# Cross-attention: who empties the small ring of banks, and what TensorE waits for before it fills them

## The chip, the cores and the metric

The kernel runs on one core of one Trainium2 chip. The metric is device time in microseconds (us) of one execution. All times below are us unless marked ns.

## The reference

One decoder layer on x of 8 batches x 256 tokens x 128: causal self-attention with rotary embedding, cross-attention, and a mixture of 8 experts of which each token takes 2. Before each part x is layer-normalised, and after it the part's result is added to x. The change touches the self-attention in one line and the cross-attention throughout. Cross-attention has 16 heads of 8 dimensions, 1601 context rows a batch, and a weight for each context row:

```python
Q, K, V = heads(norm(x) @ wq + bq), heads(ctx @ wk + bk), heads(ctx @ wv + bv)
scores  = einsum('bhqd,bhkd->bhqk', Q, K) / sqrt(8) + log(weights + 1e-20)[:, None, None, :]
attn    = softmax(scores, axis=-1)
x       = x + concat_heads(einsum('bhqk,bhkd->bhqd', attn, V)) @ wo + bo
```

## The kernel before

Stages follow one another: projections of the self-attention, self-attention (which also prepares the context's keys and values), cross-attention, experts. Nearly all waits are written by hand as semaphore waits (`wait_ge`), and each engine runs its own list in order.

**Cross-attention's work.** A batch is cut into 4 groups of 4 heads, and a group into 13 units of 128 context rows (the last has 65). The softmax needs each query's largest score ahead of the exponential, so a group's scores are computed twice. The first time they come with the queries on the partitions (`scores_rows`, L1238): 26 banks a group, 24 of 512 columns and 2 of 4x65. VectorE reduces each to row maxima (`row_max`, L1404). This runs two groups ahead. When a group is through, VectorE joins its maxima (`group_max`, L1415), GpSimd splits them into three bf16 parts (`split`, L1382), TensorE turns those (`turn_maxima`, L1256), and the result is copied out as `mrows` and sent by two DMAs into the rows of the query operand, so that the second computation subtracts the maximum by itself.

The second time the scores come with the context rows on the partitions (`scores_columns`, L1287): 4 matmuls a unit, into one half of the 4-bank tile S. ScalarE takes the exponential of that half into `probs`, and TensorE multiplies by the values (`values`, L1263; 8 matmuls in the records, in four column groups) into U, where a 9th value row of ones gives the sum for the softmax. At the end of a group ScalarE copies U to `ub` (`evacuate`, L1358).

**The ring.** Three PSUM banks, `ring`, are used in turn, for these jobs (`cross_ring`, L1118): "scores" (a bank of row scores, two a unit in most units and none in the last two groups of the last batch; in the first batch the units of the first group have three), "maxima" (the turned parts, in unit 9; in the first batch in 10, 8, 6 and 4 of its groups; in the last batch in unit 5 of the third group and in none of the fourth), "sums" (unit 3: the U of the group before, turned by TensorE), and once a batch, in its first group, "turn" (unit 5: the normalised result y, turned to yT) and "output" (unit 7: yT times wo). Each job has a running number, its use; bank use+1, use+2 are the next ones. TensorE fills a bank and raises `filled`; whoever empties it raises `drained`. In this kernel VectorE empties all of them, in order, so one counter is enough, and TensorE waits ahead of each bank for `drained >= use - 2`, which says that the job three uses back has been emptied. VectorE's part for sums is a reciprocal of the sum column and a multiply into y (`vector_sums`, L641), for the turn a copy (L654), for the output an addition to x (L660).

**TensorE's order in a unit u** (L1304 on): the columns' scores of u (`S`), the row scores of u (two banks; they lie on different halves of the array's rows, by `par`), the values of unit u-1, and then the unit's other ring job. In the last two groups of the last batch the columns' scores of u+1 are issued in place of those of u. The columns' scores wait for `exped`, that is for the exponential of u-2, whose half of S they overwrite; the values of u-2, issued before them on the same engine, have waited for the same exponential. Self-attention has the same wait at L874.

ScalarE's list has the 13 exponentials of a group and one copy of U. GpSimd's has the splits. SyncE issues the DMAs, and waits for `drained` ahead of the two with the maxima.

Of the kernel before, what the change touches and what calls it, by code (L numbers as in the profile page):

```python
# [36 lines left out]
P = 128  # L37
# [680 lines left out]
def self_attention_stage(nc, io, scr, ring, S4, U, x, v_all, bo, stacks, operands, mask, next_stacks,  # L718
                         ident, identb, context, queries):
    with ExitStack() as ctx:  # L720
# [31 lines left out]
        with nc.Block() as block:  # L752
# [65 lines left out]
            def _(pe):  # L818
# [46 lines left out]
                def batch(b, s, half, first, last):  # L865
                    n0, rb = b * SU, (SA + 1 + CH if first else SA + 1 + SRING - 3)
                    use, k = base(b, first), 0
                    for u in range(SU):
# [4 lines left out]
                        if not (first and u < 2):  # L873
                            pe.wait_ge(exped, n0 + u - 1)  # L874
# [269 lines left out]

def over_batches(batch):

    for b in range(B):
        batch(b, b == 0, b == B - 1)


def cross_attention_stage(nc, io, scr, ring, S4, U, x, stacks, ident, identb, context, queries,
                          next_norm, experts):
    with ExitStack() as ctx:
        def sb(name, shape, dt=F32):
# [13 lines left out]
        (w_in, set_up, filled, drained, maxed, scored, exped, valued, evac, normed, msplit) = sems(  # L1168
            nc, ctx, "x_w_in x_set_up x_ring_filled x_ring_drained x_maxed x_scored x_exped x_valued "
                     "x_evac x_normed x_msplit")  # L1170
# [21 lines left out]
        with nc.Block() as block:  # L1192

            @block.sync
            def _(sp):
# [7 lines left out]
                def maxima_rows(use, g):  # L1203
                    sp.wait_ge(drained, use + 1)
# [32 lines left out]
            def _(pe):  # L1237
                def scores_rows(use, r, g, a, wait):  # L1238

                    j, qt, c, par = cross_banks()[a]  # L1240
                    if wait:
                        pe.wait_ge(drained, use - 2)
# [13 lines left out]
                def turn_maxima(use, r, groups):  # L1256
                    pe.wait_ge(msplit, groups * 4)
                    pe.wait_ge(drained, use - 2)
                    pe.transpose(ring[r][:].bitcast(BF16)[0:2 * MC, 0:P],
                                 mparts[:].rearrange("p c m n -> p (c m n)"), identb[:])\  # L1260
                      .then_inc(filled, 1)

# [17 lines left out]
                for a in range(XA):  # L1280
                    scores_rows(a, a % 3, 0, a, a >= 3)
                turn_maxima(XA, XA % 3, 1)
                pe.wait_ge(load_in[1], 16 * NL)
                for a in cross_early():
                    scores_rows(XA + 1 + a, (XA + 1 + a) % 3, 1, a, True)

                def scores_columns(b, u, first):  # L1287
# [4 lines left out]
                    if not (first and u < 2):  # L1292
# [10 lines left out]
                def batch(b, first, last):  # L1303
                    use, k = base(b, first), 0  # L1304
                    for g in range(G):
                        for kt in range(KT):
# [5 lines left out]
                            for kind, a in jobs:  # L1312
                                if kind != "scores":
                                    break
# [4 lines left out]
                                scores_rows(use + k, (start_bank(first) + k) % 3, (g + ahead) % G, a, True)  # L1319
                                k += 1  # L1320
                            if tail and u + 1 < UNITS:
                                scores_columns(b, u + 1, first)
# [5 lines left out]
                            for kind, a in jobs:  # L1328
# [5 lines left out]
                                elif kind == "sums":  # L1334
                                    last_sums = use + k
                                    tensor_sums(pe, filled, evac, drained, use + k, ring[r],
                                                ub[(g - 1) % 2], b * G + g, ident)
                                elif kind == "turn":
                                    turned = use + k
                                    tensor_turn(pe, filled, drained, use + k, last_sums, a, ring[r], y,  # L1340
                                                ident)
                                else:
                                    tensor_output(pe, filled, drained, use + k, turned, a, ring[r],
                                                  yT, wo)
# [5 lines left out]
                tensor_sums(pe, filled, evac, drained, AFTER, ring[AFTER % 3],  # L1350
                            ub[(G - 1) % 2], NG, ident)
                n = AFTER + 1
                tensor_turn(pe, filled, drained, n, AFTER, range(TT), ring[n % 3], y, ident)
                tensor_output(pe, filled, drained, n + 1, n, range(TT), ring[(n + 1) % 3], yT, wo)

            @block.scalar
            def _(act):
# [5 lines left out]

                def batch(b, first, last):
                    for u in range(UNITS):
# [7 lines left out]
                        if kt == 0 and not (first and g == 0):  # L1373
                            evacuate((g - 1) % G, b * UNITS + u, None if first and g < 3 else b * G + g - 2)

                over_batches(batch)
                evacuate(G - 1, B * UNITS, NG - 2)
                norm_scalar_root(act, next_norm, EARLY_TILES)

            @block.gpsimd  # L1380
            def _(pool):
# [12 lines left out]

                pool.memset(zero[:], 0.0).then_inc(set_up, 1)
                pool.wait_ge(set_up, 1)
                split(0)
                split(1)
                with pool.Fori(2, NG) as group:
                    split(group)  # L1400

            @block.vector
            def _(dve):
# [11 lines left out]
                def group_max(uses, i):  # L1415

                    dve.wait_ge(drained, uses)
                    dve.tensor_reduce(nmax[:], pmax[i][:], AX.X, ALU.max, negate=True).then_inc(maxed, 1)  # L1418

                def maxima_out(use, r, last_slot, loads):  # L1420
                    dve.wait_ge(filled, use + 1)
                    if loads is not None:
                        dve.wait_ge(m_in[last_slot], loads * 32)
                    dve.tensor_copy(mrows[:], ring[r][:].bitcast(BF16)[0:2 * MC, 0:P])\
                       .then_inc(drained, 1)
# [4 lines left out]
                maxima_out(XA, XA % 3, 0, None)  # L1430
# [3 lines left out]
                def batch(b, first, last):  # L1434
                    use, k = base(b, first), 0
                    whole = None if first else 1
                    for g in range(G):
                        for kt in range(KT):
                            for kind, a in cross_ring(g, kt, first, last):
# [3 lines left out]
                                elif kind == "maxima":  # L1443
                                    maxima_out(use + k, r, g, b + 1)
                                elif kind == "sums":
                                    pg = (g - 1) % G
# [407 lines left out]
```

## Time and profile before

| what | value |
|---|---|
| median of 3 runs | 1005.9 (1002.69 to 1009.15) |
| the profiled execution | 1003.86, span 1002.1 |
| busy in the span: TensorE matmuls | 911.4 (91%) |
| VectorE | 805.9 (80%) |
| ScalarE | 585.3 (58%) |
| GpSimd | 190.6 (19%) |
| DMA bytes | 91.37 MB, mean 91 GB/s |
| first and last start of the cross-attention's row maxima | 275.2 and 804.5 |

How to read it: busy times are for the whole span, which has stages with different limits. A stretch's own busy times (the busy table by stretch) tell which engine is close to full there. In the timeline a row is one instruction or several of one kind that follow each other ("x2"); the first number is the start, the second the length from the first start to the last end, and a bracket at the end tells how long the engine had been idle and whose end is taken to have released it. PE is TensorE, PEld its weight loads, DVE VectorE, ACT ScalarE, POOL GpSimd. Instructions of one engine overlap a little, and the ends of matmuls are modelled.

### The profile page before, as it was taken

The numbers are of one execution on the slowest core, as the hardware profiler recorded it, in microseconds if no ns is written. First come the engines' busy times: TensorE is split into PE (matmuls) and PEld (weight loads), VectorE is DVE, ScalarE is ACT, GpSimd is POOL, SyncE is SP. The second block draws the span as 40 slices with busy tenths as digits, with TensorE's granted clock in tenths as the row PEclk, the third lists the DMA queues.
The fourth block names the chain that finished last, engine by engine and source line by source line (L and its number), as shares of the span: only waits on it lengthen the run. The fifth ranks groups of instructions, "written<-read, shape, count | busy, mean of one in ns | idle before, by whom it ended". The sixth has DMA issues, their size and how long they took to land. (4 is left out here: it accounts for less than half of the span.)

```text
span 1002.1 us, 22455 instructions
## 1 busy us (share of the span) xinstructions
PE 911.4 (91%) x8720; PEld 452.7 (45%) x8728; DVE 805.9 (80%) x1740; ACT 585.3 (58%) x681; POOL 190.6 (19%) x289
## 2 busy tenths in 40 slices
PE   1848999999389999999999999999999997999998
PEld 1424555555113333333333333333333325888887
DVE  7964878786399999999999999999999924755554
ACT  2414444445006777878878878788788795422221
POOL 8546344455500000000000000000000003200000
PEclk9979999999659999999999999999999996999999
DMA  5371877778832323242323232323233100000000
GB/s 164 126 201 31 240 239 260 251 244 262 246 123 84 59 49 74 48 76 48 75 48 75 58 65 58 65 59 65 57 65 66 18 3 1 1 12 1 10 10 10
DMA packets 60282, 91.37 MB, mean 91 GB/s; under 512 B 8865, under 2 KB 45217, under 8 KB 59801
## 3 DMA queue, kind: packets, MB, share of 16 engines
q1 hardware_dynamic: 60184, 90.04, 34.9%
q8 instruction: 66, 1.08, 0.5%
q14 instruction: 32, 0.25, 0.1%
HBM read 50.46 MB, written 37.98 MB: 88 GB/s over the span
## 5 line engine op out<-in xcount | busy, mean ns | idle before, releaser
L1371 ACT ACTIVATE x_probs<-S 128x1024 f32<-128x1024 f32 (+1 forms) x416 | 423.7, 1026 | 146.8 <-PE S L1298 135.6
L1408 DVE TENSOR_REDUCE x_pmax<-ring 128x1 f32<-128x512 f32 x768 | 476.3, 682 | 24.5 <-PE ring L1245 23.3
L1274 PE MATMUL U<-x_probs,x_v 128*9 128x256 f32 (+1 forms) x3328 | 258.4, 382 | 2.6 <-ACT x_u L1362 0.4
L1245 PE MATMUL ring<-x_k,x_q 51*128 51x512 bf16 x768 | 204.7, 394 | 18.5 <-PEq L752 9.6
L1298 PE MATMUL S<-x_q,x_k 54*128 54x256 bf16 (+1 forms) x1664 | 164.9, 276 | 0.6 <-ACT x_probs L1371 0.4
L1298 PEld LDWEIGHTS S<-x_q,x_k 54*128 54x128 bf16 (+1 forms) x1664 | 49.0, 96 | 159.8 <-issue 114.5
L1245 PEld LDWEIGHTS ring<-x_k,x_q 51*128 51x128 bf16 x768 | 63.9, 94 | 86.4 <-DVE x_pmax L1408 55.0
L1385 POOL TENSOR_TENSOR x_mparts<-x_nmax,x_zero 128x8 bf16<-128x8 f32 x32 | 6.4, 200 | 504.3 <-DVE x_nmax L1418 504.3
L956 ACT ACTIVATE s_probs<-S 128x1024 f32<-128x1024 f32 x64 | 51.7, 811 | 83.4 <-PE S L882 82.3
L1630 ACT ACTIVATE e_silu<-S 128x512 f32<-128x512 f32 x64 | 38.3, 599 | 100.6 <-PE S L1565 100.6
L1274 PEld LDWEIGHTS U<-x_probs,x_v 128*9 128x9 f32 (+1 forms) x3328 | 50.3, 88 | 101.5 <-issue 75.3
L1026 DVE TENSOR_REDUCE s_nmax<-ring 128x2 f32<-128x512 f32 (+1 forms) x96 | 59.7, 684 | 12.2 <-PE ring L832 8.2
L1678 DVE TENSOR_TENSOR e_hid<-S,e_silu 128x512 f32<-128x512 f32 x64 | 44.1, 691 | 24.6 <-PE S L1565 21.8
L1587 PEld LDWEIGHTS ring<-e_wd,e_hid 128*128 128x128 f32 x512 | 61.9, 191 | 2.4
L1587 PE MATMUL ring<-e_wd,e_hid 128*128 128x128 f32 x512 | 62.1, 275 | 0.0
L1565 PE MATMUL S<-e_x_part,e_wg_part 128*128 (+1 forms) x192 | 58.0, 411 | 1.3 <-DVE e_hid L1678 1.3
L1724 DVE SCALAR_TENSOR_TENSOR e_res<-ring,e_r_cw,e_res 128x128 f32 (+1 forms) x112 | 31.8, 345 | 32.6 <-PE ring L1587 32.3
L1565 PE MATMUL S<-e_x_part,e_wu_part 128*128 (+1 forms) x192 | 54.6, 393 | 0.0
L1565 PEld LDWEIGHTS S<-e_x_part,e_wu_part 128*128 128x128 f32 x192 | 36.5, 190 | 8.0
L1565 PEld LDWEIGHTS S<-e_x_part,e_wg_part 128*128 128x128 f32 x192 | 34.4, 193 | 7.3 <-DVE e_hid L1678 1.9
L186 POOL TENSOR_TENSOR c_rest<-c_keys,c_k 128x1601 f32<-128x1601 f32 x8 | 25.8, 3222 | 51.5 <-ACT c_k L176 51.5
L164 DVE TENSOR_TENSOR c_v<-ring,c_bv 128x128 f32<-128x128 f32 (+1 forms) x128 | 25.0, 257 | 11.7 <-PE ring L146 11.6
(179 smaller groups left out, 954.1 us busy)
## 6 DMA issues: line engine op xcount, KB each, us to landing
scr_ks<-c_k SPq DMA_DIRECT2D x48, 400.2 KB, 7.4
x_k<-scr_ks SPq DMA_DIRECT2D x64, 300.2 KB
scr_v<-c_v SPq DMA_DIRECT2D x8, 936.0 KB, 9.3
x_v<-scr_v SPq DMA_DIRECT2D x32, 234.0 KB, 4.8
c_ctx<-in_ctxT SPq DMA_DIRECT2D x8, 800.5 KB, 6.1
e_wd<-scr_ks_self SPq DMA_DIRECT2D x8, 384.0 KB, 4.6
scr_qs<-xn SPq DMA_DIRECT2D x48, 64.0 KB, 4.1
x_q<-scr_qs SPq DMA_DIRECT2D x64, 48.0 KB
```

The lines of the kernel that those rows point to most:

```text
L956: act.activation(probs[:, u % 4, :, 0:w], S[:, u % 2, :, 0:w], ACT.Exp)\
L1026: dve.tensor_reduce(out, ring[r][:].rearrange("p (n k) -> p n k", n=cnt), AX.X, ALU.max, negate=True).then_inc(drained, 1)
L1245: pe.matmul(ring[r][:], qb[g][rows, j, qt * P:(qt + 1) * P], kb[g][rows, j, RW * c:RW * (c + 1)], start=True, stop=True)\
L1274: mm = pe.matmul(U[32 * t:32 * t + VW, 0:T], vv[g][0:m, kt, t, :], probs[0:m, (g * KT + kt) % 4, par, j * T:(j + 1) * T], start=(kt == 0), ...
L1298: mm = pe.matmul(S[0:m, u % 2, par, j * T:(j + 1) * T], kb[g][rows, j, kt * P:kt * P + m], qb[g][rows, j, :], start=True, stop=True)
L1371: act.activation(probs[0:m, u % 4, :, :], S[0:m, u % 2, :, :], ACT.Exp)\
L1408: dve.tensor_reduce(pmax[i][:, par, TT * j + qt, c:c + 1], ring[r][:], AX.X, ALU.max).then_inc(drained, 1)
L1565: mm = pe.matmul(out, stationary(i), moving(j), start=(n == 0), stop=(n == len(PAIRS) - 1))
L1587: mm = pe.matmul(yb[e % 2][:, t * D:(t + 1) * D], hid[(FT * e + f) % 4][:, t * P:(t + 1) * P], wd[:, e, f, :], start=(f == 0), stop=(f == ...
L1630: act.activation(act_out[k % 2][:], gate[k % 2], ACT.Silu).then_inc(silued, 1)
L1678: dve.tensor_tensor(hid[k % 4][:], upb[k % 2], act_out[k % 2][:], ALU.mult)\
L1724: dve.scalar_tensor_tensor(out=res[:, one, :].rearrange("p t d -> p (t d)"), in0=yb[e % 2][:, t * D:(t + 1) * D], scalar=r["cw"][:, one, e ...
```

## The change

It has four parts. (1) TensorE's wait on `exped` ahead of the columns' scores is left out in both attentions, but for the last two groups, where scores are issued a unit ahead. (2) In cross-attention the maxima, the sums and the turn are emptied by ScalarE (`copy_out`), in its list right behind the exponential of the same unit; their counter is `copied`. For the sums ScalarE copies the bank to `ub`, and GpSimd makes the reciprocal (a power of -1) and the multiply (`normalise`). The output stays on VectorE. (3) As banks now come free by two counters, a table (`DRAINS`) tells for each use which counter, and which count, says that it is empty. (4) Of the two row scores of a unit, the first waits for both its own bank and the bank of the second, and the second doesn't wait (`wait` is `use + 1` for the first, `None` for the second). Where a unit has three, the third waits for its own bank. The prologue's row scores keep a wait each.

```diff
-                        if not (first and u < 2):
-                            pe.wait_ge(exped, n0 + u - 1)
...
+def cross_drains():
+    kinds = ["scores"] * XA + ["maxima"] + ["scores"] * EARLY
...
+                kinds += [kind for kind, a in cross_ring(g, kt, b == 0, b == B - 1)]
+    counts, drains = [0, 0], []
+    for kind in kinds + ["sums", "turn", "output"]:
+        i = int(kind in ("maxima", "sums", "turn"))
+        counts[i] += 1
+        drains.append((i, counts[i]))
+    return drains
...
+def wait_drained(eng, sems, use):
+    i, count = DRAINS[use]
+    eng.wait_ge(sems[i], count)
...
                 def scores_rows(use, r, g, a, wait):
-                    if wait:
-                        pe.wait_ge(drained, use - 2)
+                    if wait is not None:
+                        if wait > use:
+                            wait_drained(pe, both, use - 3)
+                        wait_drained(pe, both, wait - 3)
...
+                def sums(use, r, groups, u):
+                    pe.wait_ge(evac, groups)
+                    wait_drained(pe, both, use - 3)
...
+                def turn(use, r, groups):
+                    pe.wait_ge(normed, groups)
+                    wait_drained(pe, both, use - 3)
...
-                def scores_columns(b, u, first):
+                def scores_columns(b, u, first, ahead=False):
-                    if not (first and u < 2):
+                    if ahead:
                         pe.wait_ge(exped, b * UNITS + u - 1)
...
-                            for kind, a in jobs:
-                                if kind != "scores":
-                                    break
+                            rows = sum(kind == "scores" for kind, a in jobs)
+                            for n, (kind, a) in enumerate(jobs[:rows]):
...
-                                scores_rows(use + k, (start_bank(first) + k) % 3, (g + ahead) % G, a, True)
+                                wait = None if n % 2 else use + k + int(n + 1 < rows)
+                                scores_rows(use + k, (start_bank(first) + k) % 3, (g + ahead) % G, a, wait)
...
+                def copy_out(kind, use, r, g, loads, i):
+                    act.wait_ge(filled, use + 1)
+                    if kind == "maxima":
+                        if loads is not None:
+                            act.wait_ge(m_in[g], loads * 32)
+                        act.copy(mrows[:], ring[r][:].bitcast(BF16)[0:2 * MC, 0:P]).then_inc(copied, 1)
+                    elif kind == "sums":
+                        act.copy(ub[i][:], ring[r][:, 0:T]).then_inc(copied, 1)
+                    else:
+                        act.copy(yT[:].rearrange("p t q -> p (t q)"), ring[r][:, 0:T]).then_inc(copied, 1)
...
+                def normalise(use, n, g):
+                    part = ub[g % 2][:].rearrange("p (q h c) -> p q h c", q=TT, h=4)
+                    wait_drained(pool, both, use)
+                    pool.tensor_tensor(rec[g % 2][:], part[:, :, :, DK], inverse[:], ALU.pow)\
+                        .then_inc(inverted, 1)
+                    pool.wait_ge(inverted, n + 1)
+                    pool.tensor_tensor(
+                        y[:, :, 4 * DK * g:4 * DK * (g + 1)].rearrange("p q (h d) -> p q h d", h=4),
+                        part[:, :, :, 0:DK], rec[g % 2][:].unsqueeze(3).broadcast_to([P, TT, 4, DK]),
+                        ALU.mult).then_inc(normed, 1)
...
-                elif kind == "sums":
-                    vector_sums(dve, filled, normed, drained, use + k, b * G + g - 1,
-                                pg, ring[r], rec[pg % 2], y)
-                elif kind == "turn":
-                    vector_turn(dve, filled, drained, use + k, a, ring[r], yT)
```

## Rows read from the trace of the kernel before

**Rows 1.** Busy table: stretch, its length, busy us by engine (instructions), clock, DMA.

```profile
486.35:502.70 16.35, 16.05 (x191) 5.69 (x191) 15.84 (x31) 13.47 (x15) 0.80 (x4) 1.00 0.31 62
```

**Rows 2.** Timeline, plain unit: start us, length us, engine, line, operation.

```profile
482.64 1.28 DVE L1408 TENSOR_REDUCE x_pmax<-ring 128x1 f32<-128x512 f32 x2
```

**Rows 3.** Timeline around a group's sums.

```profile
477.98 0.68 DVE L1408 TENSOR_REDUCE x_pmax<-ring 128x1 f32<-128x512 f32 x1
...
478.72 0.09 PEld L1245 LDWEIGHTS ring<-x_k,x_q 51*128 51x128 bf16 x1 [0.34 <-DVE x_pmax L1408]
...
478.96 0.68 DVE L1408 TENSOR_REDUCE x_pmax<-ring 128x1 f32<-128x512 f32 x1
```

**Rows 4.** Timeline around a group's maxima job.

```profile
485.62 0.69 DVE L1408 TENSOR_REDUCE x_pmax<-ring 128x1 f32<-128x512 f32 x1
...
485.77 0.39 PE L1245 MATMUL ring<-x_k,x_q 51*128 51x512 bf16 x1
...
486.35 0.67 DVE L1408 TENSOR_REDUCE x_pmax<-ring 128x1 f32<-128x512 f32 x1
...
486.36 0.09 PEld L1245 LDWEIGHTS ring<-x_k,x_q 51*128 51x128 bf16 x1 [0.51 <-DVE x_pmax L1408]
```

**Rows 5.** Timeline from the maxima job to the next group's first unit.

```profile
487.24 0.39 PE L1298 MATMUL S<-x_q,x_k 54*128 54x256 bf16 x4
...
487.46 0.38 PE L1245 MATMUL ring<-x_k,x_q 51*128 51x512 bf16 x2
...
487.88 0.69 DVE L1408 TENSOR_REDUCE x_pmax<-ring 128x1 f32<-128x512 f32 x1 [0.27 <-PE ring L1245]
...
488.33 0.41 PE L1298 MATMUL S<-x_q,x_k 54*65 54x256 bf16 x4
...
488.57 0.35 PE L1251 MATMUL ring<-x_k,x_q 51*128 51x65 bf16 x8
...
489.40 0.39 PE L1298 MATMUL S<-x_q,x_k 54*128 54x256 bf16 x4
...
490.05 0.69 DVE L1408 TENSOR_REDUCE x_pmax<-ring 128x1 f32<-128x512 f32 x1 [0.21 <-PE ring L1245]
```

**Rows 6.** Timeline around a batch's turn and output, VectorE.

```profile
514.14 0.42 DVE L656 COPY x_yT<-ring 128x256 f32<-128x256 f32 x1
...
514.47 2.61 DVE L1408 TENSOR_REDUCE x_pmax<-ring 128x1 f32<-128x512 f32 x4
...
517.00 0.42 DVE L666 TENSOR_TENSOR x<-ring,x 128x256 f32<-128x256 f32 x1
...
517.53 2.48 DVE L1408 TENSOR_REDUCE x_pmax<-ring 128x1 f32<-128x512 f32 x4
```

**Rows 7.** Groups by line, whole trace; columns as in the page's part 5.

```profile
L1411 DVE TENSOR_REDUCE x_pmax<-ring 128x4 f32<-128x260 f32 x64 | 24.3, 421 | 0.0
...
L1362 ACT COPY x_u<-U 128x256 f32<-128x256 f32 x32 | 11.8, 368 | 1.0 <-PE U L1274 1.0
```

**Rows 8.** Timeline of the last group.

```profile
819.80 11.07 ACT L1371 ACTIVATE x_probs<-S 128x1024 f32<-128x1024 f32 x12
...
822.67 0.44 PE L617 MATMUL ring<-ident,x_u 128*128 128x128 f32 x2
```

**Rows 9.** Timeline of the stage's end.

```profile
832.51 0.21 DVE L645 RECIPROCAL x_rec<-ring 128x8 f32<-128x8 f32 x1 [8.89 <-PE ring L617]
...
833.03 0.44 PE L628 MATMUL ring<-ident,x_y 128*128 128x128 f32 x2 [0.56 <-DVE x_y L647]
```

**Rows 10.** Groups by line, GpSimd.

```profile
L443 POOL TENSOR_TENSOR xn<-xnT 128x256 bf16<-128x256 f32 x8 | 5.8, 723 | 3.9 <-DVE xnT L414 3.9
...
L435 POOL TENSOR_TENSOR q_rstd<-q_var,q_power 128x2 f32<-128x2 f32 x8 | 5.6, 704 | 0.6
...
L433 POOL TENSOR_TENSOR q_var<-q_meanvar,q_eps 128x2 f32<-128x2 f32 x8 | 1.6, 194 | 12.4 <-DVE q_meanvar L399 12.4
```

**Rows 11.** Busy table by stretch, the stage's prologue.

```profile
250.00:300.00 50.00, 29.99 (x118) 9.07 (x121) 30.85 (x71) 4.27 (x6) 15.47 (x24) 0.59 0.64 184
```

More of the change, by code:

```diff
@@ L1203, in maxima_rows @@
                 def maxima_rows(use, g):
-                    sp.wait_ge(drained, use + 1)
+                    wait_drained(sp, both, use)
                     for par in range(2):
@@ L1280, in _ @@
                 for a in range(XA):
-                    scores_rows(a, a % 3, 0, a, a >= 3)
+                    scores_rows(a, a % 3, 0, a, a if a >= 3 else None)
                 turn_maxima(XA, XA % 3, 1)
@@ L1349, in _ @@
                 values(B * UNITS - 1, G - 1, KT - 1, None, B - 1)
[L1350 to L1354, printed above, removed]
+                sums(AFTER, AFTER % 3, NG, ub[(G - 1) % 2])
+                turn(AFTER + 1, (AFTER + 1) % 3, NG)
+                output(AFTER + 2, (AFTER + 2) % 3, AFTER + 1)
             @block.scalar
@@ L1374, in batch @@
                             evacuate((g - 1) % G, b * UNITS + u, None if first and g < 3 else b * G + g - 2)
+                        for kind, a in cross_ring(g, kt, first, last):
+                            if kind in ("maxima", "sums", "turn"):
+                                copy_out(kind, use + k, (start_bank(first) + k) % 3, g, b + 1, (g - 1) % 2)
+                            k += 1
                 over_batches(batch)
                 evacuate(G - 1, B * UNITS, NG - 2)
+                copy_out("sums", AFTER, AFTER % 3, 0, None, (G - 1) % 2)
+                copy_out("turn", AFTER + 1, (AFTER + 1) % 3, 0, None, None)
                 norm_scalar_root(act, next_norm, EARLY_TILES)
@@ L1393, in split, with batch @@
                         .then_inc(msplit, 1)
+                def normalise(use, n, g):
[8 more added lines that the diff above has]
+                        ALU.mult).then_inc(normed, 1)
                 pool.memset(zero[:], 0.0).then_inc(set_up, 1)
-                pool.wait_ge(set_up, 1)
+                pool.memset(inverse[:], -1.0).then_inc(set_up, 1)
+                pool.wait_ge(set_up, 2)
                 split(0)
-                split(1)
-                with pool.Fori(2, NG) as group:
-                    split(group)
+                def batch(b, first, last):
+                    use, k = base(b, first), 0
+                    for g in range(G):
+                        for kt in range(KT):
+                            for kind, a in cross_ring(g, kt, first, last):
+                                if kind == "sums":
+                                    normalise(use + k, b * G + g - 1, (g - 1) % G)
+                                if kind == "scores" and a[0] == XA - 1:
+                                    split(b * G + g + a[1])
+                                k += 1
+                over_batches(batch)
+                normalise(AFTER, NG - 1, G - 1)
             @block.vector
@@ L1415, in group_max @@
                 def group_max(uses, i):
-                    dve.wait_ge(drained, uses)
+                    dve.wait_ge(drained, vector_drains(uses))
                     dve.tensor_reduce(nmax[:], pmax[i][:], AX.X, ALU.max, negate=True).then_inc(maxed, 1)
[L1420 to L1425, printed above, removed]
                 for a in range(XA):
```

62 lines of the change are left out of this document (37 added, 25 removed).

## The prediction

> **What bounds the kernel now.** I first read the busy table by stretch, for one group of 13 units in the middle of cross-attention, which is most of the kernel: in 16.35 us VectorE is busy 15.84 (97%), ScalarE 13.47 (82%); TensorE reads 16.05, but its ends are modelled, so it needs another look [rows 1]. The timeline gives it. In a plain unit VectorE reduces two banks. Two reductions take 1.28 where one takes 0.68, so they start 0.60 apart, and a unit costs it 1.20 [rows 2]. TensorE, where nothing holds it, needs 1.08: its matmuls for S (SC from here on) start at 487.24, 488.33 and 489.40 [rows 5]. So VectorE bounds the plain units, with 0.12 of slack behind it. It starves in two places only, 0.27 after the maxima job and 0.21 after the short banks of 4x65 columns [rows 5]. ScalarE comes third.
>
> **What leaves VectorE.** Per group the sums (reciprocal and multiply): they stand between reduction starts at 477.98 and 478.96, 0.98 where 0.60 is plain, so 0.38 [rows 3]. The maxima copy: between 485.62 and 486.35, 0.73, so 0.13 [rows 4]. Per batch the turn copy: it starts at 514.14, 0.60 behind a reduction, and the next starts at 514.47, so 0.33 [rows 6]. Were that all, a group would gain 0.51.
>
> **The pair's wait.** The ring has three banks. Call the foreign job's use s; the next pair is s+1, s+2. Before, s+1 waits for s-2 alone, so TensorE fills it at 485.77 while VectorE still reduces s-1, and VectorE takes it at 486.35 [rows 4]. After, the pair's one wait is for use+1, so s+1 waits for s-1 too. When VectorE ends s-1, bank s belongs to another engine and s+1 isn't even issued: VectorE is empty by construction. From start to start it then needs: s-1 until the load that it releases, 0.74 (477.98 to 478.72, [rows 3], and 485.62 to 486.36, [rows 4]), and load to reduction 0.43 (an unstalled matmul starts 487.46, VectorE follows at 487.88, 0.42 [rows 5], and 0.01 from load to matmul). Sum 1.17.
> At the sums 1.17 stands against 0.98: **+0.19**.
> At the maxima 1.17 stands against 0.73, +0.44, but part of that was lost already, so I walk it. s+1 starts 486.79, s+2 487.39, s+3 could at 487.99. The pair of s+3 needs s+1 drained: load 487.53, ready 487.96. So 487.99 against 487.88: +0.11, the old starvation gone. The pair of short banks needs s+3: 487.99 + 0.74 = 488.73, against 488.57. From there TensorE's own 1.08 leads, and the reduction that began at 490.05 is as late as that pair: **+0.16** [rows 5]. The shift reaches the next group through ScalarE's copy of U, queued behind an exponential that hangs on the same SC.
> So a group gains nothing and loses 0.35. At the turn 1.17 stands against 0.93: +0.24. At the output, which stays on VectorE, its own 0.42 of work covers the fill: 1.17 against 1.13 (0.60 + 517.00 to 517.53, [rows 6]); I count nothing, and without that cover it would be 0.2 as at the sums.
>
> **Plain pairs.** Both rows now start where the second did, side by side on two row halves of the array, and the second ends no later. What falls is the head start of the first: ready 0.74 + 0.43 = 1.17 after the start of a reduction, wanted after 1.20. I cost it at nothing; its cover is this 0.03.
>
> **The redundant wait.** SC at 488.33 stands behind one wait, at 489.40 (first of a group) behind two; they come 1.09 and 1.07 after the one before [rows 5]. A satisfied wait shows no cost. Between 0 and the rounding of 0.01 for 416 units, in TensorE's slack at that: 0.
>
> **What ScalarE takes.** 0.37 for the sums and for a turn (its 128x256 copy of U, [rows 7]), for the maxima at most the same and at least VectorE's 0.13; I take 0.3. In the middle groups that adds 0.7 to 13.5 of 16.4 and nobody waits: at the sums the next exponential hangs on an SC that TensorE issues after the sums themselves. If that cover is gone, both add up to 0.7 a group. SyncE's wait for the maxima copy ends earlier, and its two DMAs with it: hidden before, hidden after.
> In the last two groups there are no reductions, and exponentials run back to back, 12 in 11.07, 0.91 apart [rows 8]. Exponential 4 began at 822.5; the sums' matmuls start at 822.67 and fill by 823.1. A copy queued ahead of exponential 4 ends at 823.5, and it starts there: +0.9, for two sums; the one maxima copy finds its bank filled: +0.35. **+2.2**.
>
> **GpSimd.** Power of -1 on 128x8: the only power row is 128x2, 0.70, where an add of that size takes 0.19 [rows 10]. By elements it would be 0.19 + 4 x 0.51 = 2.2; I take 0.70, the same operation. Multiply on 128x64: between 0.19 (128x2) and 0.72 (128x256), by elements 0.32. Queued behind it are a group's four small splits, 9 units away. The turn waits for it, two units and the sums' own matmuls later, 2.8 after the sums start. Bank filled 0.44, copy 0.37, power, multiply and handovers of 0.06: 2.0, or 3.5 at the upper end; then TensorE stalls 0.6 seven times.
> The end of the stage: reciprocal at 832.51 to turn at 833.03, 0.52 [rows 9]. After: copy 0.37, power 0.70, multiply 0.32, handovers 0.17: 1.56. The turn copy saves 0.05. **+1.0**, at most +2.5. ScalarE's square root moves behind the turn copy, beside TensorE's output and VectorE's addition: hidden, but late next.
>
> **Sum.** The maxima 30 times (four groups in batches 0 to 6, two in the last) x 0.16 = 4.8, the sums 29 times x 0.19 = 5.5, the first batch's units of three rows counted like the others. Turn 7 x 0.24 = 1.7. Tail 2.2, end 1.0. Together +15.2 on this execution's own 1003.9 (span 1002.1 and 1.8 around it): 1019.1. The median of the three runs, 1005.9, lies 2.0 above it; to be held against such a median it is **1021**.
>
> **A rule against it.** In the stretch of the prologue, where TensorE fills one bank per reduction and is busy 30 of 50 us, its granted clock is 0.59 [rows 11]; in the middle group it is 1.00 [rows 1]. The Trainium skill, "TensorE: Matmul & The Clock Gate", section "A second HAM failure mode: psum-queue depth-cycling", says that cycling through PSUM banks with small idles at bf16 N=512 can make the clock swing. The trace so far speaks for no swing, since the changed TensorE idles only 0.4 more in 16.4. As a rival it is this: at half clock a unit takes about 2 us in place of 1.2, some 380 units, so over 1200. Chance 0.02.
>
> **Rivals.**
> A, *the 0.03 is not there.* If a pair released as one comes 0.06 later than a lone row, each of some 10 plain pairs in 30 groups costs 0.03, and each of 66 forced gaps 0.06: +13, so 1033. For it: the margin is a twentieth of a reduction. Against: each piece of the 1.17 is read from a row. 0.15.
> B, *both old starvations vanish.* Then a group costs 0.19 + 0.44 - 0.27 - 0.21 = 0.15: 4.5 + 1.7 + 3.2 = 9.4, so 1013. Against it: TensorE's 1.08 is slower than two short reductions of 0.42 [rows 7], whatever came before. 0.15.
> C, *faster.* The place is s+1: if VectorE still finds it filled on leaving s-1, 29 x 0.38, 30 x 0.13 and 7 x 0.33 go and 3.2 comes back: 1003.9 - 14.4 = 989. It decides where the forced 1.17 would be under the mean of 0.98 and 0.73, 0.86. For it: VectorE leads 97% of the time. Against: the drain that releases s+1 is the one that VectorE has just ended. 0.08.
>
> **How the numbers follow.** The forecast has 0.60 and reaches from 1010 (the starvations half recovered) to 1025 (power at its upper end, 1.5 + 4.2 more). The range takes in B and A: 1009 to 1034. About 1% is what a measurement here can tell from no change. Faster is C, 0.08. Within are B and 0.05 of the forecast's low end, 0.20. Slower are the rest, 0.72.
>
> **What would show it.** Reduction starts 1.17 apart around sums, maxima and turn, with VectorE waiting on TensorE's row matmuls at each of these 66; plain units still 1.20; a middle group 16.7; the matmuls of a pair starting together; in the tail an exponential held 0.9 after unit 3. Plain units of 1.22 or more would be A; a middle group under 16.35 would mean that the pair's wait isn't what I take it for, and C.

## The result

The changed kernel takes **1037.5 us** (1034.4 to 1039.1, four runs) against 1005.6 (1002.7 to 1009.2, four runs), a ratio of 1.031 with a 95% interval of 1.028 to 1.033. It is slower, as forecast, but by 31.9 and not by 15, and lies 3.5 above the upper end of the range. The profiled execution took 1036.98, span 1035.2, 33.1 more than the one before.

Two marks cut these 33.1. The last VectorE statistics of batch 6, just behind the last row maxima, start at 805.77 before and 834.21 after: the stretch with reductions takes **28.4** more. From there to the next stage's first aggregate it was 30.23 (to 836.00) and is 34.88 (to 869.09): **4.7** more.

**One group.** The busy table by stretch (length, then busy us and instructions of PE, PEld, DVE, ACT, POOL, then clock and DMA), for the changed kernel's middle group and for the whole middle:

```profile
489.34:506.59 17.25, 16.49 (x195) 5.09 (x199) 15.82 (x27) 14.02 (x17) 2.73 (x7) 1.00 0.32 62
300.00:800.00 500.00, 474.16 (x5404) 147.94 (x5396) 456.64 (x792) 393.45 (x453) 74.77 (x167) 0.99 0.30 59
```

17.25 stands against 16.35 [rows 1]. VectorE shows nearly the same busy time though it has lost the sums' and the maxima's work: a reduction reads 0.68 whether the next one starts 0.60 or 0.62 behind it, so the small waits of the plain units count as busy. ScalarE has its copies, 14.02 against 13.47, and GpSimd its power, and neither is near full. The clock is 1.00, so no swing. VectorE's timeline of the same group:

```profile
489.34 7.53 DVE L1499 TENSOR_REDUCE x_pmax<-ring 128x1 f32<-128x512 f32 x12 [0.56 <-PE ring L1275]
497.44 2.54 DVE L1499 TENSOR_REDUCE x_pmax<-ring 128x1 f32<-128x512 f32 x4 [0.56 <-PE ring L1275]
499.89 0.76 DVE L1502 TENSOR_REDUCE x_pmax<-ring 128x4 f32<-128x260 f32 x2
500.96 0.69 DVE L1499 TENSOR_REDUCE x_pmax<-ring 128x1 f32<-128x512 f32 x1 [0.31 <-PE ring L1275]
...
501.66 4.38 DVE L1499 TENSOR_REDUCE x_pmax<-ring 128x1 f32<-128x512 f32 x7
506.59 0.69 DVE L1499 TENSOR_REDUCE x_pmax<-ring 128x1 f32<-128x512 f32 x1 [0.56 <-PE ring L1275]
```

Two holes of 0.56 a group show, one where the maxima job stands (497.44) and one where the sums stand (506.59), both ended by TensorE's row matmuls; the hole behind the short banks is 0.31, where it was 0.21. In 300 to 800 VectorE waits so 92 times, 43.2 in all; it was 52 times and 13.0. The reduction ahead of the maxima's hole starts at 496.20, so its start to the next is 1.24, where [rows 4] had 0.73. At the sums it is 1.24 too, where [rows 3] had 0.98. And the twelve reductions of six plain units take 7.53, of which each costs (7.53 - 0.68) / 11 = **0.623**, not the 0.60 of [rows 2].

TensorE's weight loads around the maxima's hole show who was late:

```profile
495.75 0.09 PEld L1289 LDWEIGHTS ring<-identb,x_mparts 128*24 128x24 bf16 x1
496.09 0.11 PEld L1350 LDWEIGHTS S<-x_q,x_k 54*128 54x128 bf16 x4 [0.25 <-issue]
497.00 0.12 PEld L1275 LDWEIGHTS ring<-x_k,x_q 51*128 51x128 bf16 x2 [0.80 <-DVE x_pmax L1499]
```

Both rows of the pair load together (x2 in 0.12), held 0.80 by VectorE's reduction. That one started at 496.20, so its load comes 0.80 later, where [rows 4] gave 0.74 (485.62 to 486.36). The load to VectorE's next start is 0.44.

**GpSimd, ScalarE** (groups by line, columns as in the page's part 5):

```profile
L1466 POOL TENSOR_TENSOR x_rec<-x_u,x_inverse 128x8 f32<-128x8 f32 x32 | 52.3, 1635 | 111.2 <-ACT x_u L1418 111.2
L1469 POOL TENSOR_TENSOR x_y<-x_u,x_rec 128x64 f32<-128x64 f32 x32 | 9.4, 294 | 2.5
...
L1418 ACT COPY x_u<-ring 128x256 f32<-128x256 f32 x32 | 11.9, 372 | 9.5 <-PE ring L1298 9.4
L1416 ACT COPY x_mrows<-ring 24x128 bf16<-24x128 bf16 x32 | 8.1, 254 | 38.6 <-PE ring L1289 38.6
```

The power on 128x8 takes 1.64, not 0.70. Inside the stage nobody waits for it. At its end everybody does:

```profile
862.90 0.37 ACT L1418 COPY x_u<-ring 128x256 f32<-128x256 f32 x1 [0.53 <-PE ring L1298]
863.35 1.63 POOL L1466 TENSOR_TENSOR x_rec<-x_u,x_inverse 128x8 f32<-128x8 f32 x1 [8.20 <-ACT x_u L1418]
865.07 0.29 POOL L1469 TENSOR_TENSOR x_y<-x_u,x_rec 128x64 f32<-128x64 f32 x1
...
865.41 0.69 PE L1305 MATMUL ring<-ident,x_y 128*128 128x128 f32 x2 [2.55 <-POOL x_y L1469]
866.14 0.37 ACT L1420 COPY x_yT<-ring 128x256 f32<-128x256 f32 x1 [2.86 <-PE ring L1305]
...
866.57 1.23 PE L1312 MATMUL ring<-x_wo,x_yT 128*128 128x128 f32 x4 [0.46 <-ACT x_yT L1420]
867.83 0.42 DVE L666 TENSOR_TENSOR x<-ring,x 128x256 f32<-128x256 f32 x1 [32.01 <-PE ring L1312]
```

The sums' bank is full at 862.90 and the turn starts at 865.41: 2.51, where [rows 9] had 0.52. A second loss stands behind it. TensorE comes back at the lower of its two clock levels: the turn's two matmuls take 0.69, against 0.44 in [rows 9], the output's four 1.23, against 0.71 for the same four in the middle of the stage. The busy table gives the clock of the two stretches from turn to output, before and after:

```profile
833.03:834.70 1.67, 1.15 (x6) 0.72 (x6) 0.42 (x1) 0.56 (x2) 0.00 (x0) 1.00 0.00 0
```
```profile
865.41:867.80 2.39, 1.91 (x6) 1.22 (x6) 0.00 (x0) 1.64 (x2) 0.00 (x0) 0.50 0.00 0
```

### The profile page after: what moved, and what is told of

It is laid out like the page before. It is cut to its first block and busy times, and to the rows that moved or that the text cites. A ratio compares the mean times of both kernels' runs of the same rounds, so it can differ in the third digit from the quotient of the medians.

```text
span 1035.2 us, 22637 instructions
## 1 busy us (share of the span) xinstructions
PE 921.7 (89%) x8720; PEld 433.9 (42%) x8728; DVE 800.4 (77%) x1636; ACT 605.7 (59%) x753; POOL 252.4 (24%) x354
## 5 line engine op out<-in xcount | busy, mean ns | idle before, releaser
L1499 DVE TENSOR_REDUCE x_pmax<-ring 128x1 f32<-128x512 f32 x768 | 483.9, 685 | 59.4 <-PE ring L1275 59.3
L1275 PE MATMUL ring<-x_k,x_q 51*128 51x512 bf16 x768 | 166.1, 393 | 39.0 <-DVE x_pmax L1499 27.3
L1275 PEld LDWEIGHTS ring<-x_k,x_q 51*128 51x128 bf16 x768 | 49.1, 93 | 135.8 <-DVE x_pmax L1499 108.6
L1466 POOL TENSOR_TENSOR x_rec<-x_u,x_inverse 128x8 f32<-128x8 f32 x32 | 52.3, 1635 | 111.2 <-ACT x_u L1418 111.2
L1796 DVE SCALAR_TENSOR_TENSOR e_res<-ring,e_r_cw,e_res 128x128 f32 (+1 forms) x112 | 31.5, 344 | 31.9 <-PE ring L1659 31.9
```

The costliest lines, as they stand in the source:

```text
L1275: pe.matmul(ring[r][:], qb[g][rows, j, qt * P:(qt + 1) * P], kb[g][rows, j, RW * c:RW * (c + 1)], start=True, stop=True)\
L1466: pool.tensor_tensor(rec[g % 2][:], part[:, :, :, DK], inverse[:], ALU.pow)\
L1499: dve.tensor_reduce(pmax[i][:, par, TT * j + qt, c:c + 1], ring[r][:], AX.X, ALU.max).then_inc(drained, 1)
```

## The experiments

The theory after the result: the hole that the pair's wait forces costs what was forecast, and on top of it the pair is released later than a lone row, which also eats the 0.03 in every plain unit. The cause to be tested: `scores_rows` now writes **two** waits ahead of one matmul, and a matmul carries one. The other becomes an instruction of its own on TensorE's list. In the built program TensorE has 317 such wait instructions before and 647 after, all stages together. The wait written first rides on the matmul, the one written second stands alone ahead of it: here that is the one for the newer count, the wait which really blocks.

**Its own wait for each row.** The changed kernel, with

```diff
-                                wait = None if n % 2 else use + k + int(n + 1 < rows)
+                                wait = use + k
```

> The changed kernel with one edit: every row-score bank again has a wait of its own, for the job three uses back. Theory 1 (the pair's wait leaves the ring unfilled when VectorE leaves the bank before a foreign job) and theory 2 (the pair's two waits make a wait that stands as an instruction of its own, and TensorE's load comes 0.11 after the reduction's end instead of 0.05) both say that nearly all of the loss goes: middle group 16.1 to 16.4 (sums gap 0.84, maxima gap 0.60 and starvation after it 0.4), load 0.05 after the reduction, and a time of 1003 to 1008, since the last batch and the stage's end keep their 4.7. Rival 3 (ScalarE's and GpSimd's drains themselves hold TensorE or VectorE up): stays above 1020.

Measured: 1010.1 (1009.3 to 1011.3), ratio 1.005 (1.003 to 1.007). That is above the 1003 to 1008 that were expected, though the group came out as expected. 27 of the 32 us were the pair's wait, and the 4.4 that are left above before are about what the tail and the end cost (4.7). The more telling half is that no gain comes out: VectorE is rid of 0.51 of work a group, and the middle group is 16.35, as before to the hundredth.

```profile
476.83:493.18 16.35, 16.13 (x194) 5.69 (x191) 15.49 (x28) 13.88 (x17) 2.73 (x6) 1.00 0.34 63
```
```profile
476.83 13.10 DVE L1499 TENSOR_REDUCE x_pmax<-ring 128x1 f32<-128x512 f32 x21
490.31 1.29 DVE L1499 TENSOR_REDUCE x_pmax<-ring 128x1 f32<-128x512 f32 x2 [0.38 <-PE ring L1275]
```

The 0.38 of idle ahead of the second row stands two reductions behind the maxima job, where it was 0.27 [rows 5]: what VectorE no longer does, it waits. At the sums the same holds, hidden in the run of 21: from the last reduction ahead of the job to the third behind it there are 2.25 (480.42 to 482.67), and 2.26 in the kernel before (477.98 to 480.24).

**The pair alone, put on the kernel before**, in two forms. With the wait for the newer count alone (one counter, so it says both):

```diff
-                        pe.wait_ge(drained, use - 2)
+                        pe.wait_ge(drained, wait - 2)
```

and with both waits, as the changed kernel writes them:

```diff
+                        if wait > use:
+                            pe.wait_ge(drained, use - 2)
                         pe.wait_ge(drained, wait - 2)
```

> The kernel before with the pair's wait alone: the first row of a pair waits for both banks by the one counter, the second does not wait; VectorE still empties everything. Theory 1: the gaps around sums and maxima are 1.17 here too, since VectorE's own small drain fits into them, so a group costs 0.35 more: middle group 16.7, time 1016 to 1019. Rival (only a foreign drain leaves VectorE empty): 16.35 and 1005 to 1007.

> The kernel before with the pair's wait, and with the older count waited for too, as the change does it; VectorE still empties everything. Theory 2 (the newer wait then stands as an instruction of its own and releases the load 0.06 later): load 0.11 to 0.12 after the reduction, plain units 1.24 instead of 1.20, middle group 17.0 to 17.1 where the pair's wait alone gave 16.58, time 1027 to 1030. Rival (the lateness came with the drains on other engines): as the pair's wait alone, 1013 to 1016.

Measured: 1014.5 (1012.4 to 1016.4), 1.009 (1.007 to 1.011); and 1033.8 (1032.6 to 1034.4), 1.027 (1.025 to 1.030). Both expectations were off, the first too high by 1.5, the second too low by nearly 4. The timelines of VectorE, first the one wait, then the two:

```profile
484.95 7.27 DVE L1408 TENSOR_REDUCE x_pmax<-ring 128x1 f32<-128x512 f32 x12
492.14 0.20 DVE L1424 COPY x_mrows<-ring 24x128 bf16<-24x128 bf16 x1
492.70 2.48 DVE L1408 TENSOR_REDUCE x_pmax<-ring 128x1 f32<-128x512 f32 x4 [0.36 <-PE ring L1245]
...
501.53 0.69 DVE L1408 TENSOR_REDUCE x_pmax<-ring 128x1 f32<-128x512 f32 x1
```
```profile
489.28 7.53 DVE L1410 TENSOR_REDUCE x_pmax<-ring 128x1 f32<-128x512 f32 x12 [0.18 <-PE ring L1247]
496.73 0.20 DVE L1426 COPY x_mrows<-ring 24x128 bf16<-24x128 bf16 x1
497.37 2.54 DVE L1410 TENSOR_REDUCE x_pmax<-ring 128x1 f32<-128x512 f32 x4 [0.44 <-PE ring L1247]
...
506.53 0.69 DVE L1410 TENSOR_REDUCE x_pmax<-ring 128x1 f32<-128x512 f32 x1 [0.18 <-PE ring L1247]
```

With one wait a group is 501.53 - 484.95 = 16.58, the plain reductions stay at 0.60 (12 in 7.27), and the gap at the maxima is 492.70 - 491.54 = 1.16 (491.54 is the copy's start less 0.60). With two, a group is 17.25, the same as in the changed kernel, and the twelve take 7.53. The added wait is for the older count, which the newer one implies, so it never holds TensorE up by itself; with it a group costs 0.67 more. What else sets the changed kernel apart from this one in the middle, the drains' move to ScalarE and GpSimd and the redundant waits left out, is worth 0.00 there.

**The older wait left out, or the two swapped**, on the changed kernel:

```diff
-                        if wait > use:
+                        if wait > use and DRAINS[use - 3][0] != DRAINS[wait - 3][0]:
```
```diff
-                        if wait > use:
-                            wait_drained(pe, both, use - 3)
                         wait_drained(pe, both, wait - 3)
+                        if wait > use:
+                            wait_drained(pe, both, use - 3)
```

> The changed kernel with one edit: where both banks of a pair come free by the same counter, only the later count is waited for (it implies the earlier). Theory 2: the wait is attached to the matmul again, the load comes 0.05 after the reduction, forced gaps are 1.17 to 1.19 instead of 1.25, plain units 1.20 instead of 1.24, a middle group 16.7 to 16.8 instead of 17.25, time about 1021. Rival (what costs is that both rows start together, or that the first lost its head start): plain units stay at 1.24, time 1034 to 1037.

> The changed kernel with the same two waits in the other order, the newer one first, so that the older, long satisfied count is the one that stands as an instruction of its own and the newer one stays on the matmul. Theory 2 in its exact form (it matters which wait stands alone, not how many there are): as with the newest wait alone, 1020 to 1023. Rival (two waits cost by their number): 1036 to 1038.

Measured: 1021.3 (1020.3 to 1023.6), 1.017 (1.015 to 1.019), a group of 16.68, as expected; and 1019.4 (1018.0 to 1021.3), 1.013 (1.010 to 1.015), a group of 16.57:

```profile
486.12:502.69 16.57, 15.84 (x195) 4.75 (x193) 15.39 (x27) 13.96 (x17) 2.74 (x7) 1.00 0.33 64
```
```profile
486.12 7.27 DVE L1499 TENSOR_REDUCE x_pmax<-ring 128x1 f32<-128x512 f32 x12 [0.48 <-PE ring L1275]
493.87 2.48 DVE L1499 TENSOR_REDUCE x_pmax<-ring 128x1 f32<-128x512 f32 x4 [0.48 <-PE ring L1275]
```

Swapped, the kernel has as many instructions as the changed one and waits for the same two counts, and is 18 faster: 12 reductions in 7.27, holes of 0.48, a group as long as with one wait (16.58). So it isn't the number of waits or the length of TensorE's list. It is **which wait stands alone**. Where the blocking one is its own instruction, the matmul behind it starts some 0.07 later (0.80 from reduction to load, against 0.73 in the kernel with one wait: 491.54 to 492.27). Leaving the older wait out is no better than swapping, since it stays where the two counts are on different counters. The Trainium skill, "Perfetto Trace Analysis", section "Identifying Dependency Chains", says that an instruction which waits for several engines may have EventSemaphore instructions with the further conditions put ahead of it; the built program here agrees, and has them for two counts of one engine as well. What the blocking one costs is the 0.07.

**The redundant wait alone**, taken from the kernel before in both attentions:

> The kernel before without TensorE's waits for the exponential ahead of the columns' scores (kept for the last two groups). All theories: nothing, 1004.5 to 1006.5, since a satisfied wait shows no cost and TensorE has slack. Rival (each wait costs TensorE some 0.05 that reaches VectorE): 995 or less.

Measured: 1005.6 (ten runs, 1001.9 to 1007.1), 0.9995 (0.998 to 1.001). No difference is seen.

**The end on VectorE again.** The kernel with a wait for each row, its final sums and turn emptied as before:

> The kernel with a wait for each row bank (1010.1), and in addition the last sums and turn of the stage emptied by VectorE as before. If the 1.64 of GpSimd's power and its handovers are what the stage's end lost: 2.5 to 2.9 less, 1007.4. Rival (the loss is all in the exponentials held back in the last two groups): no less than 1009.5.

Measured: 1007.3 (ten runs, 1005.7 to 1010.5), 1.002 (1.000 to 1.004), 2.9 less than with the end moved. The two ratios' intervals overlap, so the profiled executions tell more: from the last sums' matmuls to the next stage's aggregate the changed kernel takes 6.66, the kernel with a wait for each row 6.23, this one 4.43, and before 3.97. So the move of the end is worth 1.8 here. The 0.46 that this kernel still has above before is the output's four matmuls, at the lower clock although the end is VectorE's again:

```profile
837.51 1.17 PE L1312 MATMUL ring<-x_wo,x_yT 128*128 128x128 f32 x4 [0.52 <-DVE x_yT L656]
```

**Fewer foreign jobs, not lighter ones.** Why is the 0.51 worth nothing? A foreign job takes a bank out of the ring's round. Call it s: from the start of reduction s-1 to that of s+3 there is 485.62 to 487.88 = 2.26 in [rows 4, 5], against 1.80 for three plain reductions, and in the kernel with a wait for each row 488.06 to 490.31 = 2.25 (its load at 488.80 less 0.74), with or without VectorE's 0.13. The rows of before give it as a sum: 0.74 from s-1 to the load of s+2 (486.36), 1.10 of TensorE's unit from there to the next row matmuls (487.46), 0.42 to VectorE (487.88). If the step is a matter of banks and of TensorE's order, it pays to drop jobs. The kernel before, with the maxima turned into unused columns of the sums' bank (unit 3) and copied from there by VectorE:

```diff
-    if kt == (10 - 2 * g if first else 9 if busy else 5) and not (last and g == G - 1):
+    if kt == (10 - 2 * g if first else 3 if busy else 5) and not (last and g == G - 1):
...
-        jobs.append(("sums", 0))
+        if jobs and jobs[-1][0] == "maxima":
+            jobs[-1] = ("sums", 1)
+        else:
+            jobs.append(("sums", 0))
```

(The banks' numbers then follow the use, `(use + k) % 3`, as a batch's uses are no multiple of three.)

> The kernel before, with the maxima of a group turned into unused columns of the sums' bank at unit 3 (outside the first batch and the last batch's third group), so that a group puts one foreign job into the ring instead of two; VectorE does the same work as before. Theory 4 (a foreign job costs the ring 2.26 from one reduction to the third after it instead of 1.80, whoever empties it, since the second row waits for the reduction before and TensorE's next unit comes 1.1 later): a middle group 15.9 to 16.1, time 993 to 998. Rival (VectorE's own work is the bound, so the number of jobs doesn't matter): 16.35 and 1005.

Measured: **993.9** (991.8 to 994.5), 0.987 (0.984 to 0.990), the fastest of all. VectorE's timeline of one group:

```profile
478.16 9.64 DVE L1418 TENSOR_REDUCE x_pmax<-ring 128x1 f32<-128x512 f32 x16
...
488.68 0.69 DVE L1418 TENSOR_REDUCE x_pmax<-ring 128x1 f32<-128x512 f32 x1 [0.21 <-PE ring L1247]
...
493.56 0.20 DVE L645 RECIPROCAL x_rec<-ring 128x8 f32<-128x8 f32 x1
493.80 0.22 DVE L647 TENSOR_TENSOR x_y<-ring,x_rec 128x64 f32<-128x64 f32 x1
493.94 0.20 DVE L1461 COPY x_mrows<-ring 24x128 bf16<-24x128 bf16 x1
494.07 1.27 DVE L1418 TENSOR_REDUCE x_pmax<-ring 128x1 f32<-128x512 f32 x2
```

A group is 494.07 - 478.16 = 15.91, with the same work on VectorE as before; the hole of 0.27 is gone and the one behind the short banks (0.21) stays. The edit also moves the maxima from unit 9 to unit 3, and no run moves them without merging, so that share isn't told apart; the 0.44 a group is what one job fewer was expected to give (2.26 - 1.80 = 0.46).

**That kernel with the job's copies on ScalarE and its normalising on GpSimd**, a wait for each row, the end on VectorE:

> Takes the kernel in which the maxima are transposed into unused columns of the sums' bank (993.9 us, group 15.91) and moves both copies and the normalisation of that one job to ScalarE and GpSimd, each row of scores with a wait of its own, the stage's end left on VectorE. It takes the two 0.21 us and the 0.43 us of VectorE's work per group that the first change took from it (about 0.5 us a group). Theory (a foreign job costs its round through the three banks, whoever drains it): the group stays at 15.8 to 16.0 us and the time at 992 to 996. Rival (VectorE's work is the bound once the waits are each row's own): group 15.4, some 31 groups x 0.5 = 15 us less, 979.

Measured: 995.3 (993.6 to 998.1), 0.991 (0.989 to 0.993). Groups of 15.97 and 15.88, so as with VectorE's copies, though VectorE has half a microsecond less to do:

```profile
477.06 9.85 DVE L1510 TENSOR_REDUCE x_pmax<-ring 128x1 f32<-128x512 f32 x16 [0.18 <-PE ring L1277]
...
492.94 7.46 DVE L1510 TENSOR_REDUCE x_pmax<-ring 128x1 f32<-128x512 f32 x12 [0.18 <-PE ring L1277]
```

It waits 0.18 at the job, and its sixteen reductions take 9.85 where they took 9.64. The step around the job is 2.25 again (492.08 to 494.33).

**TensorE's order.** The last question was whether a chain on TensorE holds that half microsecond: the second row behind a foreign job waits 0.51 for VectorE (its load at 486.36, [rows 4]), and the values and the next columns of scores stand behind it. Three kernels issue this row after the values (outside the first batch):

```diff
+                            late = rows == 2 and foreign and not first
+                            foreign = len(jobs) > rows
+                            for kind, a in jobs[:rows - late]:
...
+                            if late:
+                                a, ahead = jobs[1][1]
+                                scores_rows(use + k, (start_bank(first) + k) % 3, (g + ahead) % G, a, True)
+                                k += 1
```

> The kernel before, where in the unit after a unit with a foreign job (sums, maxima, turn, output) TensorE issues the unit's second row of scores after the probabilities-times-values work, and not before it. Theory (the 2.26 us that a foreign job takes between two plain reductions are a chain: that second row waits for VectorE, and the values and the next columns of scores, 1.1 us, stand behind it): taking the values out from behind it shortens the step to about 1.8 us at both jobs of a group; by the row that TensorE's stall there shows, 0.2 to 0.45 us less a group, time 992 to 999. Rival (the order of TensorE's work is not what bounds, the ring's three banks are): 1005, or up to 10 us more, because the late row finds VectorE idle.

> The kernel with the maxima in the sums' bank (993.9 us), with the same late second row in the unit after the one foreign job that is left. Theory of the chain: half of what the late row gives the kernel before, 0.1 to 0.25 us a group, 986 to 991. Rival: 994 or more.

> Both together: the merged job copied by ScalarE, rows with waits of their own, and the late second row. If the chain on TensorE is what hides the relief of VectorE, this is where the relief shows: 0.3 to 0.5 us a group under the merged kernel, 980 to 986. If not, as the kernel with VectorE's copies and the late row, within 2 us.

Measured: on the kernel before 1002.0 (1000.0 to 1002.9), 0.996 (0.995 to 0.998), groups of 16.26 and 16.17; on the merged kernel 998.1 (995.6 to 1001.1), 0.994 (0.992 to 0.996), a group of 16.08; on the one with its copies on ScalarE 998.8 (998.7 to 999.5), 0.994 (0.993 to 0.996), a group of 15.96, and 17.35 for the group with turn and output, where it was 16.94. The first gained 3.3, about half of the least that was expected of it, the other two lost where a gain was expected. TensorE's loads in the first of them, then VectorE in the second, show why:

```profile
486.84 0.09 PEld L1245 LDWEIGHTS ring<-x_k,x_q 51*128 51x128 bf16 x1 [0.17 <-DVE x_pmax L1414]
487.16 0.12 PEld L1274 LDWEIGHTS U<-x_probs,x_v 128*9 128x9 f32 x8 [0.23 <-issue]
487.71 0.09 PEld L1245 LDWEIGHTS ring<-x_k,x_q 51*128 51x128 bf16 x1 [0.43 <-DVE x_mrows L1430]
```
```profile
494.27 0.67 DVE L1424 TENSOR_REDUCE x_pmax<-ring 128x1 f32<-128x512 f32 x1
495.02 0.69 DVE L1424 TENSOR_REDUCE x_pmax<-ring 128x1 f32<-128x512 f32 x1
```

The stall on TensorE is gone, but the row is loaded at 487.71, behind all of the values, 0.55 after their first load. In the merged kernel VectorE starts on it 0.75 after the reduction before it (494.27 to 495.02), 0.15 late. The chain was half of the story at best. That each row that goes later costs about what the stall did is a reading of these lines, no run shows it by itself. What sets 15.9 once VectorE has half a microsecond to spare stays **open**; the merged kernel with VectorE's own copies is the best seen.

## Why the prediction was off

By its own steps:

- **What leaves VectorE brings nothing.** Right in its number, but by luck: the reason was another than it gave. It let the 0.51 go under because of the pair's wait ("were that all, a group would gain 0.51"); with a wait for each row that was all, and a group was 16.35. The 97% of VectorE was read as the bound, but round a foreign job another bound stands close under it, and of the 0.51 nothing lay on the path. Rival C, which lived on it, had no ground: with a wait for each row the kernel took 1010, not 989.
- **The forced hole.** The mechanism was right at every place: holes ended by the row matmuls at maxima, sums and turn. Its size of 1.17 holds for a pair with one wait (1.16). In the changed kernel it is 1.24, and 1.24 at the turn as well (525.69 to 526.93; the first is the last start of the run of four that begins at 523.84, its start and length less one reduction's 0.69). The walk behind the maxima was right in kind, the old hole of 0.27 is gone, and gave +0.16 and +0.19, 0.35 a group; with one wait the runs show 16.58 - 16.35 = 0.23, since a starvation of 0.08 that followed the sums goes too (12 reductions in 7.27, not 7.35).
- **Plain pairs at nothing. This is the step that failed.** The text named the cover, 0.03 between ready (1.17) and wanted (1.20), and chose to trust it. Ready is 0.80 + 0.44 = 1.24, and a unit takes 1.245. The runs put the second wait at 0.67 a group (17.25 against 16.58), over 30 groups 20. The miss is 17.9 (33.1 against 15.2): these 20, less the 3.6 by which the holes were forecast too dear (the point above, 0.12 x 30), and 1.7 more at the end. Rival A had the place and the kind of price (a pair released 0.06 later, +13, 1033), with a chance of 0.15, and took it for a matter of two rows at once. It is one of instructions. The prediction looked at two waits ahead of a matmul in one place, the columns' scores of a group's first unit (489.40, [rows 5]), both satisfied and free. Before has them elsewhere too, for the sums (`evac` and `drained`) and the maxima (the splits and `drained`), but the rows that it read show none of which the blocking one stands alone; the diff does, with `wait_drained` twice ahead of one matmul. The redundant wait was given a bound from both sides, this one none.
- **Output at nothing.** Its cover of 0.42 was too short: 528.79 to 530.03 is 1.24 against 1.13, +0.11 seven times.
- **The redundant wait at nothing.** Right, 0.9995.
- **ScalarE.** Right. No wait in the middle, and in the tail the exponential behind the sums' copy starts 1.79 after the one before it (851.17 to 852.96), so 0.88 late where 0.9 was said. Tail +1.95, forecast +2.2.
- **GpSimd and the end.** +2.7 against +1.0. The power was taken at 0.70 with 2.2 as the upper end; 1.64 lies between, nearer to the count of elements. That is +0.94. The rest, 0.7, is the clock: 0.50 from turn to output, that is 1.2 GHz. The prediction read the clock in the middle, where it was right to expect no swing (1.00), and not at the end of the stage. That the 2.5 of idle TensorE brought it down isn't shown. In the kernel with a wait for each row the turn's two matmuls stand behind the same idle and run at 1.00; with the end on VectorE again, the idles are 0.56 and 0.52, and the output still ran at 0.54 (its 1.17 above).

```profile
839.43 0.44 PE L1305 MATMUL ring<-ident,x_y 128*128 128x128 f32 x2 [2.55 <-POOL x_y L1469]
```

The Trainium skill, "Advanced Engine Details and Errata", section "Clock Domains", says that the clock of TensorE's array is gated to 1.2 GHz when it is idle; the trace agrees in part: the clock does fall to 0.50 where the stage runs out of work, but between 863 and 865, with TensorE idle, it still reads 1.00.

The sum as measured: a batch of four groups, from one join of the maxima to the fourth behind it, takes 66.49 before (474.30 to 540.79) and 70.18 after (484.32 to 554.50), 3.7 more, the turn's group included. Seven and a half batches make 27.7 of the 28.4; tail 2.0 and end 2.7.

Some of the prediction's sums are slightly off, and none changes its outcome: rival C's terms give 14.0, not 14.4; GpSimd at its upper end would stall the turn by 0.7, not 0.6; and rivals B and C are counted from 1003.9, so against a median of 1005.9 they are 2 higher, while A on top of 1021 is 1034.

## What to carry to other kernels

Count the waits ahead of one instruction: where there are two, look in the built program which of them rides on the instruction, and see to it that it is the one that blocks; here that order alone was worth 18 us. An engine that is busy 97% of a stretch isn't the bound for every part of its work: ask of the very instructions that are to go whether the next one could have started without them. In this ring of three banks each job that doesn't belong to the main stream cost some 0.45, whoever emptied it; merging two brought 12 us, moving them none. So try to merge before moving.

## What the runs showed of the hardware that was not expected

- A satisfied wait shows no cost, neither on the instruction (0.9995 without it) nor alone ahead of it (a group of 16.57 against 16.58), and a wait that blocks costs 0.07 more as an instruction of its own ahead of a matmul (0.80 against 0.73).
- GpSimd's power: 0.71 for 128x2, 1.64 for 128x8. An estimate from these two points is 0.15 for each further element of a partition and some 0.4 to begin with. A multiply on 128x64 takes 0.29.
- At the end of the stage the clock falls from 1.00 to 0.50 at a place that differs from kernel to kernel: ahead of the turn in the changed kernel (its six matmuls 1.91 in place of 1.15), ahead of or in the output with a wait for each row (1.05) and with the end on VectorE again (1.17 in place of 0.71), behind the output in the kernel before.
